# Routing work inside a fused attention and mixture-of-experts kernel, placed anew on engines, buffers and queues

### What does this kernel compute?

```
x = x + attention(layernorm(x))            # 16 heads, causal, softmax, output projection, biases
xf = layernorm(x).reshape(4096, 128)
gates = sigmoid(xf @ Wg)                   # 8 experts
vals, idx = top_k(gates, 2); vals = vals / vals.sum(-1)
shared = silu(xf @ Ws1) * (xf @ Ws3) @ Ws2
routed = sum over the 2 experts of val * (silu(xf @ We1) * (xf @ We3) @ We2)
out = x + (shared + routed) / 3
```

### What does the change do?

The steps of the routing stand later in the ring, with other places for the third batch (b = 2) than for the first two. GpSimd normalises each token row once, and a DMA (`copy_second`) makes the second copy, where GpSimd wrote both copies before (ScalarE for the last batch). For the first two batches the weights of the chosen experts and the places of the rows are computed on GpSimd (`weigh`, `pool_places`); for the third the second norm goes to VectorE. GpSimd's routing work is gathered at one point of each group, around `split_max`. On the DMA queue the row maxima of the next group (`put_max`) go ahead of the loading of the sums, and the inverse sums are stored one group later. The shared expert's weights are loaded and split in the first groups of attention. In `feed_forward` the low parts of the experts' weights move from GpSimd to VectorE, between the last steps of the shared expert, and the routing of the last batch is put ahead of more of the shared expert's steps.

```diff
...
     if b < 0:
         return None
-    return {(1, 18): ("project", 2 * b), (1, 24): ("project", 2 * b + 1), (2, 8): ("xT", 2 * b), (2, 14): ("xT", 2 * b + 1),
-            (2, 20): ("logits", b), (2, 32): ("count", b), (2, 36): ("rank", b)}.get(at)
+    if b < B - 2:
+        return {(1, 24): ("project", 2 * b), (1, 30): ("project", 2 * b + 1), (2, 32): ("xT", 2 * b), (2, 38): ("xT", 2 * b + 1),
+                (3, 6): ("logits", b), (3, 34): ("count", b), (3, 38): ("rank", b)}.get(at)
+    return {(1, 24): ("project", 2 * b), (1, 30): ("project", 2 * b + 1), (2, 26): ("xT", 2 * b), (2, 32): ("xT", 2 * b + 1),
+            (2, 38): ("logits", b), (3, 14): ("count", b), (3, 18): ("rank", b)}.get(at)
...
-CHOOSE_AT = 22
-CHOOSE_STEPS = 5
+CHOOSE_AT = (10, 12, 14, 17)
+CHOOSE_STEPS, CHOOSE_LATE = 5, 4
...
+def copy_second(sp, rt, c):
+
+    tiles = slice(SC * c, SC * c + SC)
+    sp.wait_ge(rt.xn_done, c + 1)
+    sp.dma_start(rt.token_row[:, tiles, 1, 0:D], rt.token_row[:, tiles, 0, 0:D]).then_inc(rt.copied_rows, 16)
+
+
+def divide(nc, pool, rt, c):
+
+    pool.wait_ge(rt.o_in[c % 2], 32 * (c // 2 + 1))
+    nc.gpsimd.tensor_tensor(rt.o_raw[c % 2][:], rt.o_raw[c % 2][:], rt.over_sums[c % 2][:], ALU.mult).then_inc(rt.o_done, 1)
...
+        if b < B - 2:
+            return
...
+def pool_halve(nc, pool, rt, out, table, op):
+
+    rest = rt.halves[:, 0:table.shape[1], :]
+    pool_then(pool, rt, nc.gpsimd.tensor_tensor(rest, table[:, :, 0:4], table[:, :, 4:8], op))
+    pool_then(pool, rt, nc.gpsimd.tensor_tensor(rest[:, :, 0:2], rest[:, :, 0:2], rest[:, :, 2:4], op))
+    pool_then(pool, rt, nc.gpsimd.tensor_tensor(out, rest[:, :, 0], rest[:, :, 1], op))
+
+
+def weigh(nc, pool, rt, b):
+
+    tiles = slice(TB * b, TB * b + TB)
+    pool.wait_ge(rt.member_done, b + 1)
+    pool_then(pool, rt, nc.gpsimd.tensor_tensor(rt.total[:], rt.best[:], rt.second[:], ALU.add))
+    pool_then(pool, rt, nc.gpsimd.tensor_scalar(rt.total[:], rt.total[:], float(1 + TOP), None, ALU.mult))
+    pool_then(pool, rt, nc.gpsimd.tensor_tensor(rt.total[:], rt.total[:], rt.minus_one[:], ALU.pow))
+    for k, greatest in enumerate((rt.best, rt.second)):
+        pool_then(pool, rt, nc.gpsimd.tensor_tensor(rt.token_row[:, tiles, k, D], greatest[:], rt.total[:], ALU.mult))
+
+
+def pool_places(nc, pool, rt, b):
+
+    pool.wait_ge(rt.rank_read, b + 1)
+    pool_then(pool, rt, nc.gpsimd.tensor_tensor(rt.placed[:], rt.place[:].rearrange("p (a t) e -> p a t e", a=1).to_broadcast([P, TOP, TB, NE]), rt.chosen[:], ALU.mult))
+    pool_halve(nc, pool, rt, rt.position_f[:].rearrange("p a t -> p (a t)"), rt.placed[:].rearrange("p a t e -> p (a t) e"), ALU.add)
+    nc.gpsimd.tensor_copy(rt.position[:, b, :, :], rt.position_f[:]).then_inc(rt.placed_out, 1)
...
-                if b >= 0 and r == 1:
-                    load_heads(b)
                 if n > 0 and n + 2 < NG:
 
                     sp.wait_ge(scores_done, NSTEP * n)
                     load_queries(sp, n + 2)
                     load_keys(sp, n + 2)
+                if b >= 0 and r == 1:
+                    sp.wait_ge(sums_done, b + 1)
+                    sp.dma_start(inverse_of(inverse, b), sums[:]).then_inc(inverse_out, 16)
+                    load_heads(b)
                 if n > 0:
                     store_heads(n - 1, 1)
+                store_heads(n, 0)
+                if n + 1 < NG:
+                    put_max(n + 1)
+                if n == 0:
+                    for k, w in enumerate((Ws1, Ws3)):
+                        sp.dma_start(shared_raw[:, FF * k:FF * k + FF], w).then_inc(rt.shared_in, 16)
+                    sp.dma_start(rt.shared_down[:], Ws2.rearrange("(c p) d -> p c d", p=P)).then_inc(rt.shared_in, 16)
                 if b >= 0 and r == 0:
                     load_sums(b)
-                store_heads(n, 0)
-                if b >= 0 and r == 0:
-                    sp.wait_ge(sums_done, b + 1)
-                    sp.dma_start(inverse_of(inverse, b), sums[:]).then_inc(inverse_out, 16)
-                if n + 1 < NG:
-                    put_max(n + 1)
+                if b >= 0 and r == (2 if b == B - 2 else 3):
+                    copy_second(sp, rt, 2 * b)
+                    copy_second(sp, rt, 2 * b + 1)
...
-            def normalise(c, first, last):
+            def normalise(c):
                 pool.wait_ge(rt.root_done, c + 1)
-                for n in range(SC * c + first, SC * c + last):
-                    src = keep["x_all"][:, n, :].rearrange("p (a d) -> p a d", a=1).to_broadcast([P, TOP, D])
-                    ins = nc.gpsimd.tensor_scalar(rt.token_row[:, n, :, 0:D], src, rt.mean_var[:, n, 0:1], rt.rstd[:, n:n + 1], ALU.subtract, ALU.mult)
-                if last == SC:
-                    ins.then_inc(rt.xn_done, 1)
+                for n in range(SC * c, SC * c + SC):
+                    ins = nc.gpsimd.tensor_scalar(rt.token_row[:, n, 0, 0:D], keep["x_all"][:, n, :], rt.mean_var[:, n, 0:1], rt.rstd[:, n:n + 1], ALU.subtract, ALU.mult)
+                ins.then_inc(rt.xn_done, 1)
...
-            def route(n, c):
+            def route_early(n):
                 b, r = n // GB - 1, n % GB
                 if b >= 0 and r == 1:
-                    if c == 3:
-                        divide(2 * b)
-                        divide(2 * b + 1)
-                    if c == 8:
-                        root(nc, pool, rt, keep["neg_half"], 2 * b)
-                    if c == 10:
-                        root(nc, pool, rt, keep["neg_half"], 2 * b + 1)
-                    if c == 11:
-                        normalise(2 * b, 0, SC)
+                    divide(nc, pool, rt, 2 * b)
+                    divide(nc, pool, rt, 2 * b + 1)
                 if b >= 0 and r == 2:
-                    if c < 2:
-                        normalise(2 * b + 1, 2 * c, 2 * c + 2)
-                if b >= 0 and r == 3:
-                    if c < 4:
-                        scatter(nc, pool, rt, b, c, c + 1)
-                    if c == 5:
-                        scatter(nc, pool, rt, b, 4, 9)
-                    if c >= 8:
-                        scatter(nc, pool, rt, b, c + 1, c + 2)
-                if b >= 1 and r == 0 and c == 5:
+                    root(nc, pool, rt, keep["neg_half"], 2 * b)
+                    root(nc, pool, rt, keep["neg_half"], 2 * b + 1)
+                    if b < B - 2:
+                        normalise(2 * b)
+                if b == B - 2 and r == 3:
+                    scatter(nc, pool, rt, b, 0, 7)
+                if b > 0 and r == 0:
+                    pool_places(nc, pool, rt, b - 1)
+                    scatter(nc, pool, rt, b - 1, 0, 3)
+
+            def route_late(n):
+                b, r = n // GB - 1, n % GB
+                if 0 <= b < B - 2 and r == 2:
+                    normalise(2 * b + 1)
+                if 0 <= b < B - 2 and r == 3:
+                    weigh(nc, pool, rt, b)
+                if b > 0 and r == 0:
+                    scatter(nc, pool, rt, b - 1, 3, 5)
+                if b > 0 and r == 1:
                     scatter(nc, pool, rt, b - 1, 13, 2 * TB)
+
+            def route_masks(n, c):
+                b, r = n // GB - 1, n % GB
+                if b > 0 and r == 0 and c >= 8:
+                    scatter(nc, pool, rt, b - 1, c - 3, c - 2)
+                if b > 0 and r == 1 and c < 4:
+                    scatter(nc, pool, rt, b - 1, 9 + c, 10 + c)
+                if b == B - 2 and r == 3 and 8 <= c < 11:
+                    scatter(nc, pool, rt, b, c - 1, c)
 
             spread_values(0)
             for b in range(B):
                 for c in range(NPIECE):
                     if c in DIAGONAL:
                         mask(n, c)
+                    route_masks(n, c)
                     if c == 4 and n + 1 < NG:
                         spread_values(n + 1)
+                    if c == SPLIT_AT:
+                        route_early(n)
                     if c == SPLIT_AT and n + 1 < NG:
                         split_max(n + 1)
+                    if c == SPLIT_AT:
+                        route_late(n)
                     if n == 1 and c == 5:
                         constants()
-                    route(n, c)
-
+                    if n == 2 and c == 5:
+                        pool.wait_ge(rt.shared_high, 1)
+                        nc.gpsimd.tensor_tensor(rt.shared_lo[:], shared_raw[:], rt.shared_hi[:].bitcast(F32), ALU.subtract).then_inc(rt.shared_ready, 1)
...
+                later = routing_use(n, u + 1) if u + 1 < NSTEP else None
+                if later and later[0] == "xT":
+                    copy_rows(later[1])
+                if u == 7 and routing_use(n, 6) and routing_use(n, 6)[0] == "logits":
+                    gate(nc, act, rt, n // GB - 1, ps_max[:, bank_of("logits", n // GB - 1), 0:TB * NE])
+                if u == 39 and routing_use(n, 38) and routing_use(n, 38)[0] == "logits":
```

(168 more changed lines are left out.)

23 lines of the change are left out of this document (6 added, 17 removed).

### What does the profiler show before the change?

One profiled execution on the slowest core, in us unless ns is written; L12 is line 12 of the kernel. 1 busy time (PEld: TensorE's weight loads), 2 busy tenths in 40 slices (PEclk: granted clock), 3 DMA queues, 4 the chain that ended last, 5 costly groups with the idle time before them and its releaser, 6 DMA issues. The chain is left out here.

```text
span 862.5 us, 14880 instructions
## 1 busy us (share of the span) xinstructions
PE 704.1 (82%) x4352; PEld 415.2 (48%) x4352; DVE 586.5 (68%) x1887; ACT 446.0 (52%) x978; POOL 339.2 (39%) x429
## 2 busy tenths in 40 slices
PE   3762999999988989998999898989448588899870
PEld 2651554434434434444444344443148487777760
DVE  6852999978967869787868696851276265555544
ACT  2450047767745656675655575569333125555540
POOL 5664012312212524532533543265454503555550
PEclk9685569989988879897977796989776789999995
DMA  4475011112112102113011123001350121222218
GB/s 125 140 211 123 10 41 35 29 38 47 47 30 75 33 16 56 43 52 96 22 28 51 32 65 95 6 10 27 99 171 11 40 63 47 76 80 76 76 53 292
DMA packets 78717, 57.42 MB, mean 67 GB/s; under 512 B 40128, under 2 KB 65472, under 8 KB 78640
## 3 DMA queue, kind: packets, MB, share of 16 engines
q1 hardware_dynamic: 73984, 46.66, 20.2%
q0 software_dynamic: 4320, 8.92, 3.1%
q10 hardware_dynamic: 336, 0.92, 0.4%
HBM read 32.45 MB, written 23.48 MB: 65 GB/s over the span
## 5 line engine op out<-in xcount | busy, mean ns | idle before, releaser
L914 ACT ACTIVATE probs<-ps_scores 128x512 f32<-128x512 f32 (+2 forms) x640 | 310.6, 561 | 197.5 <-PE ps_scores L1030 195.0
L1052 PE MATMUL ps_max<-k_rows,q_diag 64*128 64x512 f32 (+7 forms) x768 | 253.4, 433 | 34.7 <-DMA q_diag<-q_parts 18.6
L1030 PE MATMUL ps_scores<-q_diag,k_rows 64*128 64x512 f32 (+2 forms) x640 | 218.8, 455 | 10.4 <-DMA q_diag<-neg_max 8.6
L966 DVE TENSOR_REDUCE row_max<-ps_max 128x1 f32<-128x512 f32 x256 | 167.1, 685 | 53.2 <-PE ps_max L1052 51.5
L1090 PE MATMUL ps_out<-probs,v_one 128*32 128x512 f32 (+3 forms) x1536 | 180.8, 561 | 4.5 <-POOL probs L827 4.4
L1052 PEld LDWEIGHTS ps_max<-k_rows,q_diag 64*128 64x128 f32 x768 | 132.9, 216 | 95.7 <-DVE row_max L963 42.4
L1030 PEld LDWEIGHTS ps_scores<-q_diag,k_rows 64*128 64x128 f32 x640 | 108.0, 207 | 146.0 <-ACT probs L914 97.8
L827 POOL TENSOR_SCALAR_AFFINE_SELECT probs<-probs 128x512 f32<-128x512 f32 x128 | 81.5, 638 | 241.4 <-ACT probs L914 240.7
L963 DVE CUSTOM_DVE_ANT_0 masked<-ps_max,mask_bf 128x64 bf16<-128x64 f32 (+7 forms) x256 | 114.7, 453 | 48.7 <-PE ps_max L1052 46.2
L963 DVE CUSTOM_DVE_ANT_0 masked<-ps_max,mask_bf,row_max 128x512 bf16<-128x512 f32 (+7 forms) x256 | 131.4, 513 | 5.0 <-PE ps_max L1052 4.6
L1258 POOL DMA_INDIRECT y_tok<-y,rows x71 | 68.0, 957 | 88.8 <-DVE y L1330 72.1
(11 more groups left out here) (188 smaller groups left out, 907.0 us busy)
## 6 DMA issues: line engine op xcount, KB each, us to landing
rows<-x_sorted SPq DMA_DIRECT2D x71, 65.0 KB
q_diag<-q_parts SPq DMA_DIRECT2D x64, 72.0 KB
spare<-y_tok SPq DMA_DIRECT2D x16, 256.0 KB, 6.0
k_rows<-k_parts SPq DMA_DIRECT2D x60, 64.0 KB
heads_out<-heads SPq DMA_DIRECT2D x128, 18.0 KB
x_all<-in_L_attn_x SPq DMA_DIRECT2D x4, 512.0 KB
q_parts<-qh SPq DMA_DIRECT2D x8, 256.0 KB
k_parts<-kh SPq DMA_DIRECT2D x8, 256.0 KB
```

What stands on the lines that cost most here:

```text
L914: nc.scalar.activation(probs[:, c % SLOTS_P, h:h + together, 0:w], ps_scores[:, i % 4, 0:together * w].rearrange("p (h w) -> p h w", h=tog ...
L966: ins = nc.vector.reduce_max(best, src, AX)
L1030: nc.tensor.matmul(out, k_rows[slot][rows, P * j:P * j + P], moving, start=True, stop=True).then_inc(scores_done, 1)
L1052: ins = nc.tensor.matmul(ps_max[:, bank, at:at + n], q_diag[slot][rows, i, :, :].rearrange("p h r -> p (h r)"), k_rows[slot][rows, key:key ...
```

### How long did it take before?

| | before |
|---|---|
| median of three runs | 861.42 us |
| profiled execution: own time | 864.27 us |
| profiled execution: span | 862.5 us |
| mean granted TensorE clock | 0.843 |
| TensorE busy | 704.1 us (82%) |
| VectorE busy | 586.5 us (68%) |
| ScalarE busy | 446.0 us (52%) |
| GpSimd busy | 339.2 us (39%) |

### Did it help?

Change in run time: -4.1%.

| | before | after |
|---|---|---|
| median of ten runs each | 860.95 us | 823.5 us |
| ratio, with its 95% interval | | 0.959 (0.954 to 0.964) |
| profiled execution: own time | 864.27 us | 823.0 us |
| profiled execution: span | 862.5 us | 821.3 us |
| mean granted TensorE clock | 0.843 | 0.875 |

What follows compares the result with a forecast made beforehand. TensorE was taken to bound attention. Waits 15, clock 3 and shared stage 8 summed to 26 us at best, about 23 after a few us lost to GpSimd's bundles: 838 us predicted, range 820 to 856 us.

Steps and rivals of the forecast that it cites:

- The two waits: In attention, TensorE's three waits for neg_max (8.6 us) and six for token_rows (6.7 us) should go, nearly all 15.3 us counting.
- I add little for the clock, some 3 us: In attention's slow windows, TensorE's clock rises from 0.72 and 0.83 by a few hundredths, gaining some 3 us.
- The deduction for GpSimd's bundles: In attention, a few us lost to GpSimd's work ahead of split_max, taking the gain from 26 to about 23 us.
- The rival that made the kernel slower through this: Division, places and scatters delay split_max; scores wait about 3 us in nine groups, 27 against 23 us: 866 us; slower 0.10.
- Weights and places computed on GpSimd: In attention, work added to GpSimd falls into time in which it waits for the maxima anyway; no gain was counted.
- The shared stage: After attention: first up-projection 5 us earlier, normalising 2 us saved, low parts on VectorE cost up to 3; about 8 us gained.

### Why was the prediction right, and where its sum was off?

The prediction said 838 us, 820 to 856 us, faster; measured 823.5 us. Direction and path held. Its gain of 23 us was too small against 37.5 us, by the size of one term above all.

**The main cause: TensorE's waits inside attention, and the clock behind them.** TensorE sets the pace of attention, and the kernel before let it wait for late routing work. Between the first and the last turn of the row maxima attention went from 471.3 to 431.1 us. Of these 40.1 us, 17.6 us are idle time of TensorE that went, and 22.5 us are the same matmuls running shorter, at a granted clock of 0.875 over the whole program instead of 0.843. (About 3 us of the 40.1 lie in stretches where nothing is routed yet, and aren't the routing's.) Two moves, made alone in the old kernel, show it: the row maxima put ahead of the sums in the DMA queue gave a ratio of 0.988, the second norm written once instead of twice by GpSimd gave 0.986, and both together 0.970, about 25 us of the 37.5. With the old queue order put back into the changed kernel the ratio went from 0.959 to 0.970: 11.4 us of waits for the maxima returned, 4.8 us of waits for GpSimd's division went, and attention grew by 13.0 us where batches are routed.

**The two waits.** The prediction counted 8.6 us for the maxima, held in the queue behind the sums, and 6.7 us for the transposes, which waited for normalised rows. Both waits went, and the idle time that went (17.6 us) is close to the 15.3 us that it had summed. That closeness is partly luck. With the two moves alone in the old kernel the waits went, but only 12.1 us of idle time, as TensorE then waited longer for VectorE's row maxima and for the keys; the other parts of the change brought the rest, and a new wait for the division (4.8 us) took some of it back.

**The step that failed: "I add little for the clock, some 3 us".** That term measured 22.5 us. Slow windows (0.72 and 0.83) were read as a state that would improve by hundredths. They followed idle time, short waits as well as long ones. In the old kernel, behind one idle gap of 3.45 us, four microseconds had a clock of 0.61, and a score matmul of 512 columns took 0.79 instead of 0.39 us. Ahead of that gap 12.26 us stood at 0.74, with nothing before them but 1.1 us of idle time in short pieces. With the maxima put ahead in the queue the whole stretch ran at 1.00 and took 29.45 instead of 36.83 us; why the slow part ahead of the gap went too, no run shows. In the Trainium skill, "TensorE: Matmul & The Clock Gate", Part 1, the clock has two levels, 1.2 and 2.4 GHz, and is set by how busy the engine has been lately. The trace agrees: the windows from 274.6 to 280 and 280 to 285 us, behind 8.6 us in which TensorE was busy for 6.6, stand at 0.52 and 0.50, and the next one, behind 10.3 busy of 10.4 us, at 1.00:

```profile
266.00:274.57 8.57, 6.58 (x48) 3.62 (x44) 6.57 (x21) 5.91 (x12) 3.12 (x4) 1.00 0.26 69
274.57:280.00 5.43, 5.29 (x19) 2.54 (x20) 2.74 (x12) 1.15 (x3) 0.73 (x2) 0.52 0.03 7
280.00:285.00 5.00, 5.00 (x24) 2.00 (x26) 2.59 (x13) 1.78 (x4) 0.00 (x0) 0.50 0.02 3
285.00:290.00 5.00, 5.00 (x35) 2.43 (x27) 4.97 (x20) 3.20 (x8) 1.64 (x2) 1.00 0.00 0
```

The columns are length, busy us (and instructions) of TensorE, its weight loads, VectorE, ScalarE and GpSimd, then the clock, the DMA share and GB/s. Against the kernel before, six of the seven other kernels traced lost 1.0 to 1.3 us of busy time in attention for each microsecond of idle time; the seventh, the changed one with the old queue order, lost 2.3 us.

**The deduction for GpSimd's bundles.** A few us were taken off because division, places and scatters stand ahead of the split of the maxima. No wait of TensorE for the maxima is left, so nothing was lost there. GpSimd did come late to the split in places: its waits for the negated maxima inside attention fell from 15 to 9. The rival that made the kernel slower through this did not happen (27 us lost against 23 us gained gives 865 us, not the 866 us stated).

**What the prediction left out.** Weights and places computed on GpSimd were counted as nothing. With them on VectorE again the changed kernel had a ratio of 0.972 instead of 0.959, in other runs than its own, and TensorE's wait for VectorE before it turns the maxima rose from 3.6 to 6.3 us.

**The shared stage.** Predicted 8 us, measured 3.3 us (92.1 to 88.8 us). Its pieces came about: the first up-projection starts 5.6 us earlier, normalising takes 1.28 instead of 4.03 us, and the last scatter starts 34.7 us into the stage instead of 41.4 us. But the scatter isn't what ends the stage. It ends 31 us before the slots begin in the kernel before and 34 us in the changed one; the 16 steps of the shared expert end last. With routing put ahead of them, VectorE's third product of the shared expert comes 7.0 us later than before (31.2 against 24.2 us into the stage), its eighth 2.3 us earlier. So the 6.7 us by which the scatter starts earlier don't show in the stage's length; this is read from the two traces, and no run tested it.

**What stays open.** How the remaining 10 us or so beside the two moves (25 us, 18 to 32 by the interval) divide between the later ring uses, the single copy under them and VectorE's relief isn't settled. The shared stage takes 3 to 5 us of it (87.1 to 88.8 us in the four traces that have its change, 90.5 to 92.3 us in the four that don't). Putting both copies back on GpSimd, and putting weights and places back on VectorE, each cost more by the runs (1.2 and 1.3%) than by the single traces (1.4 and 7.0 us). The later ring uses were never run alone.

### What carries over to other kernels?

On an engine that sets the pace, price a wait with what the clock does behind it: here each microsecond of idle time that left attention went with about another of slower matmuls. Look into a slow stretch in windows of a few microseconds before treating its mean clock as given. In an in-order DMA queue, put the transfer that the pacing engine waits for ahead of one that stands behind another engine's result. Before counting an earlier start as a gain, look which of two chains ends the stage.

### What did the runs show that was not expected?

- A wait of 3.45 us on TensorE was followed by about 4 us at a clock of 0.61; three such waits, 8.6 us together, were worth about 10 us in the runs and 12.1 us in the part of the trace where batches are routed.
- The clock also fell with no long wait in sight: in the kernel before it stood at 0.50 from 238 to 244 us, behind 1.1 us of idle time in pieces of at most 0.60 us.
- Normalising four tiles on VectorE took 4.03 us while GpSimd subtracted weights, and 1.28 us without that. In the Trainium skill, "GPSIMD Engine Reference", 1. Specifications, GpSimd's interfaces to SBUF are shared with VectorE. The trace agrees for VectorE's side, with 3.1 times the duration; GpSimd's three subtractions took 3.73 us beside the tiles, 1.24 us each, and two in other places 2.52 us.
- In both kernels the shared expert's steps stall while the last scatter's sixteen indirect DMAs are issued (TensorE waits 8.55 us before and 9.47 us after, once). No run took this apart.
